# First attention: the load of a chunk's x for the norm, issued ahead of the stores of an earlier chunk

## What was changed

The load of x for chunk c+3 is issued at the head of the loop of chunk c, ahead of the stores of c; the load for chunk 2 is issued before the loop. Before, the load for c+2 stood at the head of the loop of c, behind the stores of c-1 and the reloads of xout. The condition that each load waits for is the same as before: that the norm of the chunk before it has been made.

```diff
                 y.wait_ge(xg_n_v, 1)
                 for j in range(NT):
                     load_xo(0, j)
+                load_x(2)
                 for c in range(NCH):
-                    if c + 2 < NCH:
-                        load_x(c + 2)
+                    if c + 3 < NCH:
+                        load_x(c + 3)
                     for j in range(NT):
                         for eh in range(2):
                             b, n = fills.at["out", 0, c, j, eh]
```

## The program it belongs to

```python
x = x + attn_a(layernorm(x))     # 16 heads of 64; mask: own block of 64, or one of 8 global tokens
x = x + ffn(layernorm(x))        # 8 routed experts, best 2, and 2 shared ones
x = x + attn_b(layernorm(x))     # causal, ALiBi, 4 key/value heads
x = x + ffn(layernorm(x))

# attn_a
q, k, v = (split_heads(x @ W + b) for W, b in ((Wq, bq), (Wk, bk), (Wv, bv)))
scores = einsum('bhqd,bhkd->bhqk', q, k) / 8
attn = softmax(where(mask, scores, -inf))
out = einsum('bhqk,bhkd->bhqd', attn, v) @ Wo + bo
```

## Where the time went without the edit

| | before |
|---|---|
| time, median of 3 (lowest to highest) | 4063.99 us (4062.42 to 4065.12) |
| the profiled execution, its own time | 4071.57 us |
| its span on the slowest core | 4069.3 us |
| spans of the 8 cores | 4036.5 to 4069.3 us |
| TensorE busy | 3310.0 us (81%) |
| VectorE busy | 1342.2 us (33%) |
| ScalarE busy | 1539.7 us (38%) |
| share of the load of xf from x in the chain that ended last | 5% |

### One profiled run, no edit

The page is one execution under the profiler, slowest core; times in us unless marked ns, Lnnn a source line. Parts: engine busy times, 40 slices in busy tenths (PEclk is TensorE's granted clock), DMA queues, the critical chain, the costliest instruction groups (busy, mean ns, idle before and its releaser), DMA issues.

```text
span 4069.3 us, 72505 instructions; the slowest of 8 cores (4036.5 to 4069.3 us)
## 1 busy us (share of the span) xinstructions
PE 3310.0 (81%) x25142; PEld 1917.3 (47%) x25492; DVE 1342.2 (33%) x2397; ACT 1539.7 (38%) x2803; POOL 455.2 (11%) x479
## 2 busy tenths in 40 slices
PE   4976666962799999794888898899883599999887
PEld 2433332421477776342444444445441367777333
DVE  3433322434532222453433222221104352222444
ACT  1322121312223332010367788889891213333100
POOL 0000000000033331221000000000000023332221
PEclk9988887985899999897899888999795699999999
DMA  9144656466568897866211110100006648888874
GB/s 173 42 96 87 109 104 114 73 140 213 176 222 264 264 258 210 290 218 168 80 63 64 43 64 22 43 17 28 7 22 202 228 140 264 263 279 204 285 250 163
DMA packets 147605, 605.46 MB, mean 149 GB/s; under 512 B 29416, under 2 KB 29800, under 8 KB 131584
## 3 DMA queue, kind: packets, MB, share of 16 engines
q0 software_dynamic: 58384, 254.27, 26.2%
q1 hardware_dynamic: 88880, 346.55, 24.5%
HBM read 608.44 MB, written 213.94 MB: 202 GB/s over the span
## 4 chain that ended last, share of the span: by engine, by line
PE 65%; DMA 18%; DVE 7%; issue 5%; ACT 3%; DVEq 1%; POOL 1%; SPq 0%; ACTq 0%; POOLq 0%
PE pf L1211 13%; PE pf L1142 7%; PE pf L1225 7%; PE pf L1948 6%; DMA xf<-x 5%; DMA xout<-Yd,f_slot 5%; PE pf L1974 5%; PE pf L1158 4%; PE pf L359 4%; DMA xf<-Xa 4%; ACT b_PT L2218 3%; PE pf L367 3%; PE pb L2004 3%; PE pf L482 3%; PE pb L1920 2%
## 5 line engine op out<-in xcount | busy, mean ns | idle before, releaser
L2218 ACT ACTIVATE b_PT<-pf,alibi_sb 128x512 bf16<-128x512 f32 (+3 forms) x1657 | 882.0, 673 | 206.7 <-PE pf L1948 118.1
L1211 PE MATMUL pf<-f_xgT,f_W 128*128 128x256 bf16 x4992 | 557.7, 273 | 6.0 <-DVE f_xgT L1513 6.0
L1211 PEld LDWEIGHTS pf<-f_xgT,f_W 128*128 128x128 bf16 x4992 | 488.2, 98 | 78.8 <-issue 6.6
L1656 ACT ACTIVATE f_sA<-pf 128x512 bf16<-128x512 f32 x284 | 169.6, 597 | 932.0 <-PE pf L1142 464.2
L1526 DVE SCALAR_TENSOR_TENSOR f_Hs<-pf,f_sA 128x512 bf16<-128x512 f32 x284 | 195.4, 690 | 829.5 <-PE pf L1211 662.4
L1948 PE MATMUL pf<-xf,b_KT 64*128 64x512 bf16 (+3 forms) x1609 | 422.9, 375 | 46.2 <-ACT b_PT L2218 21.2
L1142 PE MATMUL pf<-xnT,f_W 128*128 128x512 bf16 x2006 | 447.7, 382 | 9.8 <-DMA f_W<-ffw 5.4
L1974 PEld LDWEIGHTS pf<-b_Vaug,b_PT 128*128 128x128 bf16 x5565 | 280.9, 101 | 240.1 <-issue 148.2
L1974 PE MATMUL pf<-b_Vaug,b_PT 128*128 128x65 bf16 x5565 | 339.5, 199 | 39.7 <-DVE b_Otok L2126 34.9
L1142 PEld LDWEIGHTS pf<-xnT,f_W 128*128 128x128 bf16 x2048 | 201.3, 98 | 252.3 <-issue 15.8
L1158 PE MATMUL pf<-f_W,f_Hs 128*128 128x512 bf16 x1002 | 247.1, 406 | 73.2 <-DVE f_Hs L1526 31.7
(11 more groups left out here) (247 smaller groups left out, 3359.3 us busy)
## 6 DMA issues: line engine op xcount, KB each, us to landing
Yd<-xout SPq DMA_DIRECT2D x156, 512.0 KB
xf<-Xa SPq DMA_DIRECT2D x24, 2048.0 KB, 10.1
Xa<-xout SPq DMA_DIRECT2D x64, 512.0 KB, 2.9
ffw<-f_w POOLq DMA_DIRECT2D x10, 2048.0 KB, 27.6
xf<-x SPq DMA_DIRECT2D x32, 512.0 KB, 36.0
xout<-x SPq DMA_DIRECT2D x32, 512.0 KB, 16.1
XnT<-xnT SPq DMA_DIRECT2D x16, 1024.0 KB, 10.0
f_W<-ffw SPq DMA_DIRECT2D x8, 2048.0 KB, 12.2
```

The source lines that it names most:

```text
L1211: ins = t.matmul(pf[b][:, TS * hh:TS * hh + TS], W[:, i % 2, col:col + 128], xgT[:, i % 2, ic, :], start=(ic == 0), stop=(ic == 7), skip_g ...
L1656: s.activation(sA[:, q % 2, :], pf[b][:, 0:512], AF.Silu).then_inc(drained[b], 1)
L2218: ins = s.activation(PT[:, u % NP, qa:qb], pf[b][:, qa:qb], AF.Exp, bias=alibi_sb[:, col:col + 1])
```

## Expected

The prediction took the middle chunks of the first attention to be bound by the late load of x. Between 175 us by periods and 155 us by idle time it took 170 us off, for 3894 us, range 3872 to 3935.

## On the chip

Run time went down by 3.9%.

The changed kernel takes 3907.62 us (median of 4, 3899.59 to 3911.59) against 3 executions of the kernel before in the same comparison, with a median of 4063.99 us (4062.42 to 4065.12). The ratio is 0.9613, with a 95% interval of 0.959 to 0.9636, so about 157 us are gone.

A forecast was written before the change was run, and what follows sets the result against it.

The forecast's parts named there:

- The bound: First attention, chunks 1 to 5: the chain of waits runs through the load of x, 36.24 us in chunk 3.
- The sum in the attention: Chunks 1 to 5: 563.1 us fall towards five times chunk 0's 77.6 us, 388 us; 170 us taken as gain.
- idle time alone: Chunks 1 to 5: the gain counted only from TensorE's idling behind VectorE, 155 us.
- Hidden latency: Between a norm and the next statistics: about 47 us cover the load's 36 to 39 us, perhaps a few us left.
- The rival: Attention periods: denser casts, stores and loads queue, x lands as late, 3 us lost per period; 4079 us, chance of slower 0.02.
- The step that missed: Attention to whole kernel: later stages keep their length, so the 170 us come off the whole time, giving 3894 us.

## Review

### Why the prediction was right, and where it was off

**The cause.** The kernel lost its time in five stalls, one in each of chunks 1 to 5, in which VectorE waited for the x of a later chunk (165.9 us in all) and TensorE behind it (155.1 us). x was requested within a few microseconds of GpSimd's weight casts (433.66 us against 431.14 and 433.68 us in chunk 3), because both followed the stores, and took a median of 36.8 us to land. The change asks for it about 49 us ahead of its reader, in a quieter stretch, and it lands in 6.0 us. Two runs show that it was this meeting. With the old order of loads and stores kept and only the start of most casts made 10 to 37 us later, x landed in 9.9 us and the kernel took 3908.16 us, against 3907.62 us for the change. With x moved ahead of the reload of xout but still beside the casts, VectorE still waited 106.3 us for it and only 62 of 170 us were won in the five periods. So the place in SyncE's order counts for something beside the casts, and for nothing without them.

**The bound was read rightly.** The forecast said that the chain of waits runs through this load in each of chunks 1 to 5. With the early load given to three of the five chunks, their periods fell to 77.7 to 78.8 us and the other two stayed at 110.0 and 112.3 us.

**The sum in the attention was right, in part by luck.** The forecast took chunk 0, which has no such wait, as the model of a period; that gave 175 us, idle time alone gave 155 us, and 170 was chosen between them without a working of its own. The five periods fell by 170.3 us on core 0, to 78.6 us each where chunk 0 has 77.4 us, and the attention ended 169.7 us sooner in the mean of the eight cores. Idle time alone fell short mainly by what the clock gave back: TensorE's busy time in these periods fell from 393.04 to 380.31 us as the granted clock rose from 0.84 to 0.99.

**Hidden latency: right, but the size was off.** About 47 us of lead were forecast, and 49 us were measured in chunk 3. The forecast let the load take 36 to 39 us within it, with a few microseconds perhaps left over. It took 6.0 us and nothing was left. The 36 us were not a property of the load but of the moment at which it was asked for. The forecast did not see this: it called the load contended and carried the contended time over to the new place.

**The rival, a pile-up of casts, stores and loads in shorter periods, did not come.** The DMA engines' share rose from 0.52 to 0.72 and stayed short of full; the periods are all between 77.7 and 79.3 us. The reload of xout lands before its residual in all chunks but the last. There the same meeting remains: the reload, issued within 5 us of two casts, took up to 36.7 us, and VectorE waited 13.3 us for it (16.3 us in the kernel before).

**The step that missed is from the attention to the whole.** The forecast took 170 us off the measured time of 4064 us and gave 3894 us; 3907.62 us were measured, 14 us more, inside the range of 3872 to 3935 us. The stages behind kept their length in the mean of the cores (3160.3 and 3160.8 us), as forecast. But the time is that of the slowest core, and in the profiled executions that core stood 8.1 us above the mean before and 17.9 us after; the profiled execution of the kernel before also took 7.6 us more than the 4064 us, that of the changed kernel 4.0 us more than its median. Core 6, the slowest after, won 170.8 us in the attention and then took 14.8 us longer for the rest, while core 0's rest was 1.2 us shorter. As far as these executions show, the change does not widen this distance: in all four executions of the changed kernel it was 10.5 to 17.9 us, and in six executions of the kernel before in other comparisons 15.1 to 25.6 us, with times of 4071.5 to 4089.7 us. So the 4064 us stood low for that kernel. Over all of these executions the mean of the eight cores is 4061.6 us before (seven executions) and 3889.8 us after (four), 172 us apart. Why one execution spreads more than another is open.

**Why a load suffers beside the casts is argued, not shown.** The casts hardly paid for the meeting: those of 2 MB landed in a median of 26.4 us before and 26.3 us after, where x fell from 36.8 to 6.0 us. In 417 to 480 us of core 0 before, the DMA view counts (queue: packets, MB, share of 16 engines; q0 carries the casts, q1 SyncE's transfers):

```profile
q0 software_dynamic: 160, 3.67, 50.3%
q1 hardware_dynamic: 1568, 5.70, 33.0%
```

A packet of the casts is 3.67 MB / 160 = 23 KB, one of SyncE's transfers 5.70 MB / 1568 = 3.6 KB. By the shares of 16 engines over 63 us, an estimate from these rows, a packet of the casts holds an engine for about 3.2 us and one of SyncE's for about 0.2 us. The Trainium skill, in "DMA: Bandwidth & Descriptors", section "Queues, rings and completion order", says that each DMA engine takes turns between the queues that have work, a whole packet at a time. The landing times fit that, but no trace here shows the turns themselves. If they are taken so, a load beside a cast gives up most of the engines' time, wherever it stands in its own queue, which would explain why standing ahead of the reload helped so little. No run here varied the packets' size.

### What to carry to other kernels

A load's latency in a trace belongs to the moment of its request: look at what else starts on the same event, here the casts released by the same stores that SyncE had just waited for. Such a meeting can be parted from either side, by asking for the data as soon as its buffer is free, or by hanging the background traffic on an event behind the load's landing; both gave the same time here. For the size of the gain, take a period of the same loop that lacks the wait: it holds the clock's share too, which summed idle time leaves out; and compare the mean of the cores too, as the slowest of eight stood 8 to 26 us above it here, from one execution to the next of the same kernel.

### What the runs showed of the hardware

- The issue of a transfer on SyncE can itself be slow while casts are in flight. In the kernel with x between stores and reload, issuing one store took 5.57 us, where the median of that line is 0.326 us, and it held back the x load behind it. In the kernel with all casts behind the attention no issue of a store of xout took over 0.33 us, and none of an x or xout load over 1.15 us (core 0, up to 710 us). The chain of the kernel with x between stores and reload shows the long one (start, us, what):

```profile
292.12 5.57 SPq L960
```

- The two sides of the meeting paid unequally: the 2 MB casts landed in a median of 26.4 us before and 26.3 us after (core 0, about 200 to 600 us), while the 0.5 MB loads of x took 36.8 us before and 6.0 us after.
- Filling TensorE's gaps raised its granted clock, from 0.84 to 0.99 over the five periods of core 0; from 210 to 590 us it was 0.99 on each of the eight cores, all of them at the same work.
